# A recommendation model's embedding gather on one core: the rows that two other engines fetched singly go to the gather engine, and the one-hot table moves to the first parts

## The chip, the cores and the metric

The kernel runs on one core of one Trainium2 chip. The metric is the device time in microseconds (us), as the median of three runs; less is better. Engines are named as in the profile: PE is the tensor engine (PEld its weight loads), DVE the vector engine, ACT the scalar engine, POOL the GpSimd engine, SP the engine that here only issues transfers. A name with q (SPq, ACTq) is that engine's sequencer, which issues transfers.

## The reference

512 samples, 13 numerical features, 26 tables of 6250 rows with 128 float32 each. Everything is float32.

```python
emb = jax.vmap(lambda tab, idx: tab[idx])(tables, cat_features)      # 26 x 512 x 128
emb_btd = jnp.transpose(emb, (1, 0, 2))
wide_num = jax.nn.relu(numerical @ w_wide + b_wide)
linear_output = jnp.sum(emb_btd, axis=1) + wide_num
x = jnp.concatenate([numerical, emb_btd.reshape(512, 26 * 128)], axis=1)
x = jax.nn.relu(x @ W1 + b1)                                         # 3341 -> 256
x = jax.nn.relu(x @ W2 + b2)                                         # 256 -> 128
return jax.nn.sigmoid(x @ W3 + b3 + linear_output)                   # 512 x 128
```

An index beyond the table is clamped, a negative one is counted from the end. So each sample needs one row of each of the 26 tables, for the sum over the tables and for the first layer.

## The kernel before

The 512 samples are four chunks of 128. A tile (t, c) is the 128 rows that chunk c needs of table t, one row on each partition of `emb[:, t, c, :]`. Of the 26 x 4 = 104 tiles, the four of table 12 (`PICK_TABLE`) are never gathered; the other 100 are fetched, in three ways:

- POOL gathers 97 tiles, each by one indirect DMA (`gather`, L289) that takes its row numbers from a column of `row_idx`. The very first, tile (0, 0), takes them from `first_row`, which is computed ahead of the rest from a small transfer of its own.
- SP fetches tiles (0, 2) and (0, 3) row by row: `load_places` loads 32 byte offsets from `cat_byte` into registers, and `fetch_row` (L248) issues one DMA of 512 bytes for each row, 256 in all. They stand on SP's queue behind the four transfers of W1.
- ACT fetches tile (0, 1) in the same way, four rows (`ROWS_A_STEP`) after each of its copies, 128 in all.

**Parts.** The body works on `PARTS`, 46 pairs of tiles: for each of 23 tables (all but 12, 23 and 24) the part q = 0 with chunks 0 and 2, and the part q = 1 with chunks 1 and 3. Table 0 stands late in the list: part (0, 0) has index 36, part (0, 1) has index 43, since their rows come singly. POOL gathers in the order of the parts (`BODY_TILES`), and after them the eight tiles of the late tables 23 and 24, a pair for each chunk. It waits for nothing between gathers; `emb` holds every tile.

**One part.** PE waits for the part's gathers (and, before the change, for the single rows of a tile in `fetched`), and for DVE's sum of the part two before, and transposes both tiles into PSUM (`turn_part`, L340). ACT copies the result to `emb_t` (L591, `copied`), DVE adds it to `emb_sum` (L522, `added`), and PE multiplies `emb_t` by the table's two 128-column blocks of W1 (`sum_part`, L354). In float32 each product is two passes, so that a part is four matmul instructions for the sum and two for the transposes.

**Table 12** is read whole instead of gathered: 49 blocks of 128 rows (the last has 106) in `block_rows`, loaded by ACT in 13 transfers (`load_piece`, L235 and L239), 256 KB each. For each block DVE makes a one-hot matrix of 128 x 512 (`hot_block`, L509) in a ring of six, and PE multiplies the block by it and accumulates in one PSUM bank (`pick_block`, L363). The first one-hot waits for `pick_row`, which DVE computes from `pick_cat` (L496 to L502). `PICK_PARTS` says beside which parts the blocks run: `blocks(i)` spreads the 49 blocks over parts 2 to 37, one or two at each. ACT issues transfer i of the 13 after its copy of part i. After the last block ACT copies the bank (L594), and at part `PICK_END` (39) DVE adds it to the sum (L532) and PE multiplies it by W1 (`sum_picked`, L372).

The order on PE, which runs its instructions as written:

```python
turn_part(0)
for i in range(LAST):
    if i + 1 < LAST:
        turn_part(i + 1)
    for j in blocks(i):
        pick_block(j)
    if i + 1 < LAST:
        sum_part(i)
    if i == PICK_END:
        sum_picked()
```

**Late stage.** The eight late tiles are turned and multiplied one by one (`turn_tile` L394, `sum_tile` L403), and between them each chunk whose tiles are complete goes through layer 2 (L418), the sum over the tables (L413), layer 3 (L426), ACT's sigmoid (L613) and SP's store (L273).

Of the kernel before, what the change touches and what calls it, by code (L numbers as in the profile page):

```python
# [4 lines left out]

F32 = mybir.dt.float32
I32 = mybir.dt.int32
U8 = mybir.dt.uint8
ALU = mybir.AluOpType
ACT = mybir.ActivationFunctionType  # L10

P = 128
LATE_TABLES = (23, 24)
LATE = len(LATE_TABLES)
SLOTS = 6
BY_SYNC = [(0, 2), (0, 3)]
BY_SCALAR = [(0, 1)]
REGS = 32
ROWS_A_STEP = 4
PICK_TABLE = 12  # L20
PICK_RING = 6
PICK_PIECE = 4
# [3 lines left out]
def build(nc, num, cat, tables, w_wide, b_wide, W1, b1, W2, b2, W3, b3, out):  # L26
# [5 lines left out]
    K0 = NUM + 1  # L32
    BODY = T - LATE
    TILES = LATE * CH
    ROW = D * 4
    PER = V // P
    REST = V - PER * P
    BLOCKS = PER + 1
# [5 lines left out]

    assert all(t == 0 for t, c in BY_SYNC + BY_SCALAR)
    OTHERS = [t for t in range(1, T) if t not in LATE_TABLES and t != PICK_TABLE]
    PARTS = [(t, q) for t in OTHERS[:-4] for q in range(2)] + [(0, 0)]  # L50
    PARTS += [(t, q) for t in OTHERS[-4:-1] for q in range(2)] + [(0, 1)]
    PARTS += [(t, q) for t in OTHERS[-1:] for q in range(2)]
    LAST = len(PARTS)
    assert HALF == 2 and LAST == (BODY - 1) * 2 and PARTS[0][1] == 0 and PARTS[1][1] == 1


    PICK_PARTS = (2, LAST - 8)
    PICK_END = LAST - 7

    def tiles(i):  # L60
        t, q = PARTS[i]
        return [(t, q + 2 * j) for j in range(HALF)]
# [2 lines left out]
        lo, hi = PICK_PARTS  # L65
        return range((i - lo) * BLOCKS // (hi - lo), (i + 1 - lo) * BLOCKS // (hi - lo)) if lo <= i < hi else range(0)

    def rows_apart(t, c):
        return (t, c) in BY_SYNC + BY_SCALAR

    BODY_TILES = [(0, 0)] + [tile for i in range(LAST) for tile in tiles(i) if tile != (0, 0) and not rows_apart(*tile)]

    def part_of(t, c):
        return PARTS.index((t, c % 2))

    def by_pool(i):
        return sum(not rows_apart(t, c) for t, c in tiles(i))

    rows = tables.rearrange("t v d -> (t v) d")
    row_bytes = tables.bitcast(U8).rearrange("t v d -> t (v d)")  # L80

    ctx = ExitStack()
    with ctx:  # L83
# [40 lines left out]
        cat_lim = sb("cat_lim", [T * CH, P])  # L124
        cat_neg = sb("cat_neg", [T * CH, P])
        cat_row = sb("cat_row", [T * CH, P])
        cat_byte = sb("cat_byte", [T * CH, P], I32)
        base = sb("base", [P, T, CH], I32)
        row_idx = sb("row_idx", [P, T * CH], I32)

# [56 lines left out]
        cat_steps = sem("cat_steps")  # L187
        index_turned = sem("index_turned")
        rows_ready = sem("rows_ready")
        bytes_ready = sem("bytes_ready")  # L190
        fetched = {tile: sem(f"fetched{tile[0]}_{tile[1]}") for tile in BY_SYNC + BY_SCALAR}

        pick_cat_loaded = sem("pick_cat_loaded")
        blocks_loaded = [sem(f"blocks_loaded{i}") for i in range(PIECES)]
# [43 lines left out]
            else:  # L238
                eng.dma_start(block_rows[0:REST, PER, :], tables[PICK_TABLE, PER * P:V, :]).then_inc(blocks_loaded[i], 16)  # L239

        def load_places(eng, t, c, lo):
            regs = [eng.alloc_register(f"at{c}_{lo + i}") for i in range(REGS)]
            eng.load(regs, cat_byte[t * CH + c:t * CH + c + 1, lo:lo + REGS])
            return regs

        def fetch_row(eng, reg, t, c, b):
            at = eng.snap(reg, donate=True, min_val=0, max_val=(V - 1) * ROW)
            eng.dma_start(emb[b:b + 1, t, c, :].bitcast(U8), row_bytes[t:t + 1, bass.ds(at, ROW)]  # L248
                          ).then_inc(fetched[t, c], 16)

        block = ctx.enter_context(nc.Block())

        @block.sync
        def _(sp):
            with nc.allow_non_contiguous_dma(reason="one index for each partition"):
                sp.dma_start(first_cat[:, :], cat[0:1, 0:P].rearrange("a p -> p a")).then_inc(first_loaded, 16)
            for i, loaded in enumerate(w1_loaded):
                lo, hi = W1_CUTS[i], W1_CUTS[i + 1]
                sp.dma_start(w1[:, lo:hi, :], W1[NUM + lo * D:NUM + hi * D, :].rearrange("(t d) n -> d t n", d=D)
                             ).then_inc(loaded, 16)  # L260


            sp.wait_ge(bytes_ready, 1)
            for t, c in BY_SYNC:
                for lo in range(0, P, REGS):
                    regs = load_places(sp, t, c, lo)
                    for i in range(REGS):
                        fetch_row(sp, regs[i], t, c, lo + i)
                    del regs

            for c in range(CH):
                sp.wait_ge(y_ready, c + 1)
                sp.dma_start(out[chunk(c), :], y[:, c, :]).then_inc(stored, 16)  # L273
            sp.wait_ge(stored, 16 * CH)
# [30 lines left out]
        def _(pe):  # L305
# [24 lines left out]
                                ident[0:KH + 2, 0:KH + 2]).then_inc(vecs_turned, 1)  # L330

            def turn_part(i):
                if by_pool(i):
                    pe.wait_ge(gathered[i], 16 * by_pool(i))
                if i >= 2:
                    pe.wait_ge(added, i - 1)
                for j, (t, c) in enumerate(tiles(i)):
                    if (t, c) in fetched:
                        pe.wait_ge(fetched[t, c], 16 * P)
                    mm = nc.tensor.transpose(turn[i % 2][:, chunk(j)], emb[:, t, c, :], ident[:, :])  # L340
                mm.then_inc(turned, 1)

# [110 lines left out]
        def _(dve):  # L453
# [22 lines left out]
            nc.vector.tensor_tensor(row_idx[:, :], idx_bank[:, 0:T * CH], base[:, :, :].rearrange("p t c -> p (t c)"),  # L476
                                    ALU.add).then_inc(rows_ready, 1)

            nc.vector.tensor_scalar(cat_byte[:, :], cat_row[:, :], float(ROW), None, ALU.mult).then_inc(bytes_ready, 1)

            dve.wait_ge(num_turned, 1)
            nc.vector.tensor_copy(num_t[:, :], num_bank[0:K0, :]).then_inc(num_copied, 1)  # L482
            dve.wait_ge(wide_done, 1)
# [81 lines left out]
        @block.scalar  # L565
        def _(act):
            act.dma_start(cat_sb[:, :], cat.rearrange("t (c p) -> (t c) p", p=P)).then_inc(cat_loaded, 16)
            act.wait_ge(ones_ready, 1)
            act.dma_start(num_sb[:, :, 0:NUM], num.rearrange("(c p) k -> p c k", p=P)).then_inc(num_loaded, 16)
            act.dma_start(w1_num[:, :], W1[0:NUM, :]).then_inc(w1_num_loaded, 16)  # L570
            act.dma_start(w_wide_sb[0:NUM, :], w_wide).then_inc(small_loaded, 16)
            act.dma_start(w_wide_sb[NUM:K0, :], b_wide.unsqueeze(0)).then_inc(small_loaded, 16)
            act.dma_start(b3_sb[:, :], b3.partition_broadcast(P)).then_inc(small_loaded, 16)
            act.dma_start(vec_rows[0:KH, :], b1.rearrange("(k p) -> k p", p=P)).then_inc(small_loaded, 16)
            act.dma_start(vec_rows[KH:KH + 1, :], b2.unsqueeze(0)).then_inc(small_loaded, 16)
            act.dma_start(vec_rows[KH + 1:KH + 2, :], W3.rearrange("p a -> a p")).then_inc(small_loaded, 16)
            act.dma_start(w2[:, :, :], W2.rearrange("(k p) n -> p k n", p=P)).then_inc(small_loaded, 16)

            act.dma_start(pick_cat[:, :], cat[PICK_TABLE, :].partition_broadcast(P)).then_inc(pick_cat_loaded, 16)

            act.wait_ge(ident_steps, 2)
            nc.scalar.activation(table_warm[:, :], ident[0:1, 0:1], ACT.Sigmoid)

            act.wait_ge(bytes_ready, 1)
            places = [(t, c, b) for t, c in BY_SCALAR for b in range(P)]
            regs = []
            for i in range(LAST):
                act.wait_ge(turned, i + 1)
                if i >= SLOTS:
                    act.wait_ge(used, i - SLOTS + 1)  # L590
                nc.scalar.copy(emb_t[:, i % SLOTS, :], turn[i % 2][:, 0:HW]).then_inc(copied, 1)  # L591
                if i == PICK_PARTS[1] - 1:
                    act.wait_ge(hot_used, BLOCKS)
                    nc.scalar.copy(pick_t[:, :], pick_bank[:, :]).then_inc(pick_copied, 1)  # L594
                if i < PIECES:
                    load_piece(act, i)
                for t, c, b in places[i * ROWS_A_STEP:(i + 1) * ROWS_A_STEP]:
                    if b % REGS == 0:
                        regs = load_places(act, t, c, b)
                    fetch_row(act, regs.pop(0), t, c, b)  # L600

            def copy_tile(n):
                act.wait_ge(late_turned, n + 1)
                nc.scalar.copy(late_t[:, n, :], late_turn(n)).then_inc(late_copied, 1)  # L604

            def relu_h1_low(c):
                act.wait_ge(h1_low_done, c + 1)
                nc.scalar.activation(h1[:, 0, chunk(c)], first_chunk(0, c), ACT.Relu,
                                     bias=b1_col[:, 0:1]).then_inc(h1_low_ready, 1)

            def squash(c):
                act.wait_ge(final_done, c + 1)
                nc.scalar.activation(y[:, c, :], total_of(c), ACT.Sigmoid,  # L613
                                     bias=wide[:, c:c + 1]).then_inc(y_ready, 1)

            act.wait_ge(vecs_ready, 1)
            act.wait_ge(wide_ready, 1)
            for c in range(CH):
                copy_tile(c * LATE)
                if c >= 1:  # L620
                    relu_h1_low(c - 1)
                if c >= 2:
                    squash(c - 2)
                copy_tile(c * LATE + 1)
            relu_h1_low(CH - 1)
            squash(CH - 2)
            squash(CH - 1)
# [23 lines left out]
```

## Time and profile before

| | us |
|---|---|
| median of three runs | 136.65 (136.6 to 137.36) |
| the profiled execution's own time | 137.52 |
| its span | 135.7 |
| its TensorE clock, as granted | 0.997 |
| busy in the span: PE / POOL / DVE / ACT | 117.6 / 95.6 / 50.2 / 24.1 |

The span runs from the first to the last instruction of the profiled execution; the 1.8 us between it and that execution's own time lie around it. All rows below come from this one execution, so that sums from them stand against 137.52, and a difference is carried over to the median. Transfers that an engine's sequencer issues are not counted as busy.

### The profile page before, as it was taken

How to read it: one execution, taken by the hardware profiler on the slowest of the kernel's cores; microseconds unless marked ns; L12 is line 12 of the kernel's file. 1: busy time of each engine (PE TensorE's matmuls, PEld its weight loads, DVE VectorE, ACT ScalarE, POOL GpSimd, SP SyncE). 2: the span in 40 equal slices, each digit the busy share in tenths (PEclk: the TensorE clock that was granted, in tenths of full speed). 3: DMA queues.
4: the chain of work that ended last, by engine and by line, in shares of the span. 5: the costliest groups of instructions: out<-in, count | busy, mean ns of one | idle time of the engine just before them, and what ended most of it. 6: DMA issues, size and time to landing. Idle time of an engine off the chain costs nothing.

```text
span 135.7 us, 2276 instructions
## 1 busy us (share of the span) xinstructions
PE 117.6 (87%) x476; PEld 77.9 (57%) x476; DVE 50.2 (37%) x131; ACT 24.1 (18%) x65; POOL 95.6 (70%) x106
## 2 busy tenths in 40 slices
PE   0593669999999978899999899999989999869972
PEld 0353436666666635566665465656556578558861
DVE  2400723336234532235534153534343151324530
ACT  0130112112112211111212111211111041213522
POOL 3778778777778777777777777787877877777400
PEclk9999999999999999999999999999999999999998
DMA  3999977976657945745534523532422542421201
GB/s 80 309 308 288 282 183 188 140 197 168 196 80 187 144 63 61 53 55 57 51 66 51 54 61 42 53 68 41 51 62 51 46 73 40 51 65 46 75 19 41
DMA packets 11101, 14.07 MB, mean 104 GB/s; under 512 B 3164, under 2 KB 7871, under 8 KB 11087
## 3 DMA queue, kind: packets, MB, share of 16 engines
q0 software_dynamic: 3104, 6.36, 33.5%
q1 hardware_dynamic: 4624, 3.80, 9.6%
q10 hardware_dynamic: 3359, 3.76, 9.4%
q14 instruction: 10, 0.08, 0.2%
q8 instruction: 4, 0.07, 0.2%
HBM read 13.65 MB, written 0.26 MB: 103 GB/s over the span
## 4 chain that ended last, share of the span: by engine, by line
POOL 67%; issue 22%; DMA 4%; PE 3%; DVE 1%; POOLq 1%; ACT 0%; DVEq 0%
POOL emb L289 67%; DMA emb<-in_L_rec_tables,row_idx 3%; DMA first_cat<-in_r_cat_features 2%; POOLq L83 1%; PE first_layer L403 1%; PE first_layer L418 1%; PE total L426 1%; PE total L308 0%; ACT y L613 0%; PE turn L394 0%; DVE cat_row L472 0%; DVE row_idx L476 0%; PE total L413 0%; DVE first_row L464 0%; DVE first_lim L459 0%
## 5 line engine op out<-in xcount | busy, mean ns | idle before, releaser
L289 POOL DMA_INDIRECT emb<-in_L_rec_tables,row_idx x96 | 93.2, 970 | 29.4 <-issue 29.0
L354 PE MATMUL first_layer<-emb_t,w 128*128 128x256 f32 x184 | 49.8, 395 | 0.0
L363 PE MATMUL total<-hot,block_rows 128*128 128x512 f32 (+1 forms) x98 | 48.9, 603 | 0.0
L354 PEld LDWEIGHTS first_layer<-emb_t,w 128*128 128x128 f32 x184 | 35.8, 200 | 20.7 <-issue 17.8
L522 DVE TENSOR_TENSOR emb_sum<-turn,emb_sum 128x256 f32<-128x256 f32 x44 | 18.7, 425 | 61.3 <-ACT emb_t L591 61.2
L591 ACT COPY emb_t<-turn 128x256 f32<-128x256 f32 x46 | 17.2, 373 | 92.0 <-PE turn L340 74.2
L340 PE MATMUL turn<-ident,emb 128*128 128x128 f32 x92 | 19.3, 294 | 7.0 <-DMA emb<-in_L_rec_tables,row_idx 6.8
L509 DVE TENSOR_SCALAR hot<-pick_row,row_no 128x512 f32<-128x512 f32 x49 | 23.6, 503 | 0.0
L340 PEld LDWEIGHTS turn<-ident,emb 128*128 128x128 f32 x92 | 12.3, 147 | 15.9 <-DMA emb<-in_L_rec_tables,row_idx 12.4
L363 PEld LDWEIGHTS total<-hot,block_rows 128*128 128x128 f32 (+1 forms) x98 | 16.1, 194 | 6.2 <-issue 6.2
L403 PE MATMUL first_layer<-late_t,w 128*128 128x128 f32 x32 | 4.9, 280 | 0.0
L322 PE MATMUL first_layer<-num_t,w_num 13*128 13x256 f32 x8 | 3.8, 649 | 0.8 <-DVE num_t L482 0.8
L403 PEld LDWEIGHTS first_layer<-late_t,w 128*128 128x128 f32 x32 | 4.3, 194 | 0.2
L552 DVE TENSOR_TENSOR emb_sum<-turn,emb_sum 128x128 f32<-128x128 f32 x8 | 2.3, 291 | 5.1 <-ACT late_t L604 5.1
L308 PE MATMUL total<-ident,cat_row 104*128 104x104 f32 x1 | 0.4, 407 | 4.0 <-DVE cat_row L472 4.0
L326 PE MATMUL total<-w_wide_sb,num_t 14*128 14x1 f32 x8 | 1.9, 350 | 2.2 <-DMA w<-in_L_rec_W 2.2
L394 PE MATMUL turn<-ident,emb 128*128 128x128 f32 x8 | 2.5, 310 | 1.3 <-DMA emb<-in_L_rec_tables,row_idx 1.3
L322 PEld LDWEIGHTS first_layer<-num_t,w_num 13*128 13x128 f32 x8 | 2.5, 325 | 1.8 <-DVE num_t L482 1.3
L326 PEld LDWEIGHTS total<-w_wide_sb,num_t 14*128 14x128 f32 x8 | 1.8, 324 | 3.0 <-DMA w<-in_L_rec_W 3.0
L485 DVE TENSOR_SCALAR wide<-total,b_sb 128x4 f32<-128x4 f32 x1 | 0.2, 220 | 8.0 <-PE total L326 8.0
L604 ACT COPY late_t<-turn 128x128 f32<-128x128 f32 x8 | 2.1, 266 | 5.2 <-PE turn L394 5.2
L308 PEld LDWEIGHTS total<-ident,cat_row 104*128 104x128 f32 x1 | 0.2, 183 | 4.0 <-issue 4.0
(49 smaller groups left out, 33.6 us busy)
## 6 DMA issues: line engine op xcount, KB each, us to landing
emb<-in_L_rec_tables SPq DMA_DIRECT2D x256, 0.5 KB
block_rows<-in_L_rec_tables ACTq DMA_DIRECT2D x12, 256.0 KB, 6.2
w<-in_L_rec_W SPq DMA_DIRECT2D x2, 1152.0 KB, 13.6
emb<-in_L_rec_tables ACTq DMA_DIRECT2D x128, 0.5 KB
emb<-in_L_rec_tables,row_idx POOLq DMA_INDIRECT x96, 4.0
w<-in_L_rec_W SPq DMA_DIRECT2D x1, 768.0 KB, 5.4
w<-in_L_rec_W SPq DMA_DIRECT2D x1, 256.0 KB, 3.0
pick_cat<-in_r_cat_features ACTq DMA_DIRECT2D x1, 256.0 KB, 9.2
```

The source lines that it names most:

```text
L289: nc.gpsimd.indirect_dma_start(emb[:, t, c, :], None, rows, bass.IndirectOffsetOnAxis(ap=index, axis=0)).then_inc(landed, 16)
L322: nc.tensor.matmul(first_half(k, q), w1_num[:, chunk(k)], cols, start=True, stop=True)
L326: mm = nc.tensor.matmul(wide_cols[:, c:c + 1], num_t[:, chunk(c)], w_wide_sb[:, :], start=True, stop=True)
L340: mm = nc.tensor.transpose(turn[i % 2][:, chunk(j)], emb[:, t, c, :], ident[:, :])
L354: mm = nc.tensor.matmul(first_half(k, q), w1[:, t, chunk(k)], emb_t[:, i % SLOTS, :], start=False, stop=False, skip_group_check=True)
L363: mm = nc.tensor.matmul(pick_bank[:, :], block_rows[0:n, j, :], hot[0:n, j % PICK_RING, :], start=(j == 0), stop=(j == PER))
L394: nc.tensor.transpose(late_turn(n), emb[:, LATE_TABLES[g], c, :], ident[:, :]).then_inc(late_turned, 1)
L403: mm = nc.tensor.matmul(first_chunk(k, c), w1[:, LATE_TABLES[g], chunk(k)], late_t[:, n, :], start=False, stop=False, skip_group_check=True)
L509: nc.vector.tensor_scalar(hot[:, j % PICK_RING, :], pick_row[:, :], row_no[:, j:j + 1], None, ALU.is_equal).then_inc(hot_ready, 1)
L522: nc.vector.tensor_tensor(emb_sum[:, q, :], turn[i % 2][:, 0:HW], emb_sum[:, q, :], ALU.add).then_inc(added, 1)
L552: nc.vector.tensor_tensor(sum_chunk(c), late_turn(n), sum_chunk(c), ALU.add).then_inc(late_added, 1)
L591: nc.scalar.copy(emb_t[:, i % SLOTS, :], turn[i % 2][:, 0:HW]).then_inc(copied, 1)
```

## The change

All 100 tiles are gathered by POOL; the single rows by SP and ACT are gone, with their registers, byte offsets (`cat_byte`, one DVE instruction at L479) and semaphores. Table 0 goes back to the head of the parts, so `PARTS` is in order of tables. The 13 transfers of table 12 are issued by ACT one after the other, ahead of its first copy, and the 49 blocks run beside parts 1 to 12 (four each, five at one of them); `sum_picked` comes after part 14.

```diff
-BY_SYNC = [(0, 2), (0, 3)]
-BY_SCALAR = [(0, 1)]
-REGS = 32
-ROWS_A_STEP = 4
...
-    OTHERS = [t for t in range(1, T) if t not in LATE_TABLES and t != PICK_TABLE]
-    PARTS = [(t, q) for t in OTHERS[:-4] for q in range(2)] + [(0, 0)]
-    PARTS += [(t, q) for t in OTHERS[-4:-1] for q in range(2)] + [(0, 1)]
-    PARTS += [(t, q) for t in OTHERS[-1:] for q in range(2)]
+    OTHERS = [t for t in range(T) if t not in LATE_TABLES and t != PICK_TABLE]
+    PARTS = [(t, q) for t in OTHERS for q in range(2)]
...
-    PICK_PARTS = (2, LAST - 8)
-    PICK_END = LAST - 7
+    PICK_PARTS = (1, 13)
+    PICK_END = 14
...
-    BODY_TILES = [(0, 0)] + [tile for i in range(LAST) for tile in tiles(i) if tile != (0, 0) and not rows_apart(*tile)]
+    BODY_TILES = [tile for i in range(LAST) for tile in tiles(i)]
...
-            sp.wait_ge(bytes_ready, 1)
-            for t, c in BY_SYNC:
-                for lo in range(0, P, REGS):
-                    regs = load_places(sp, t, c, lo)
-                    for i in range(REGS):
-                        fetch_row(sp, regs[i], t, c, lo + i)
-                    del regs
...
-                if by_pool(i):
-                    pe.wait_ge(gathered[i], 16 * by_pool(i))
+                pe.wait_ge(gathered[i], 16 * HALF)
...
-                    if (t, c) in fetched:
-                        pe.wait_ge(fetched[t, c], 16 * P)
...
-            nc.vector.tensor_scalar(cat_byte[:, :], cat_row[:, :], float(ROW), None, ALU.mult).then_inc(bytes_ready, 1)
...
-            act.wait_ge(bytes_ready, 1)
-            places = [(t, c, b) for t, c in BY_SCALAR for b in range(P)]
-            regs = []
+            for i in range(PIECES):
+                load_piece(act, i)
             for i in range(LAST):
                 act.wait_ge(turned, i + 1)
...
-                if i < PIECES:
-                    load_piece(act, i)
-                for t, c, b in places[i * ROWS_A_STEP:(i + 1) * ROWS_A_STEP]:
-                    if b % REGS == 0:
-                        regs = load_places(act, t, c, b)
-                    fetch_row(act, regs.pop(0), t, c, b)
```

## Rows read from the trace of the kernel before

**Rows 1.** The page, share of the chain that ended last, by engine.

```profile
POOL 67%; issue 22%; DMA 4%; PE 3%; DVE 1%; POOLq 1%; ACT 0%; DVEq 0%
```

**Rows 2.** Chain that ended last, in order of time: the landing of the last gather.

```profile
126.30 3.47 DMA emb<-in_L_rec_tables,row_idx
```

**Rows 3.** Timeline of POOL: start us, us, instruction, idle before and releaser.

```profile
3.57 1.11 POOL L289 DMA_INDIRECT emb<-in_L_rec_tables,first_row  x1 [1.50 <-DVE first_row L464]
5.10 0.94 POOL L289 DMA_INDIRECT emb<-in_L_rec_tables,row_idx  x1 [0.41 <-DVE row_idx L476]
...
125.06 0.94 POOL L289 DMA_INDIRECT emb<-in_L_rec_tables,row_idx  x1 [0.30 <-issue]
126.30 0.94 POOL L289 DMA_INDIRECT emb<-in_L_rec_tables,row_idx  x1 [0.30 <-issue]
```

**Rows 4.** Waits of PE: engine, line, waited for: us in total, times, longest.

```profile
PE turn L340 <- DMA emb<-in_L_rec_tables,row_idx: 6.8, 9, 1.4
```

**Rows 5.** Costliest groups: count, busy us, mean ns, idle before; then min/median/max ns.

```profile
L289 POOL DMA_INDIRECT emb<-in_L_rec_tables,row_idx x96 | 93.2, 970 | 29.4 <-issue 29.0
...
L289 POOL DMA_INDIRECT emb<-in_L_rec_tables,row_idx x96: 940/944/1203, 5.1 to 126.3; - x96
```

**Rows 6.** Gathers (L289) by stretches: us, POOL busy, count, granted clock, DMA share, GB/s.

```profile
40.20:48.50 8.30, 6.44 (x6) 1.00 0.80 151
103.70:127.30 23.60, 17.92 (x19) 1.00 0.34 55
```

**Rows 7.** The one-hot group of DVE, and two of its instructions beside a gather.

```profile
L509 DVE TENSOR_SCALAR hot<-pick_row,row_no 128x512 f32<-128x512 f32 x49 | 23.6, 503 | 0.0
...
45.11 0.87 DVE L509 TENSOR_SCALAR hot<-pick_row,row_no 128x512 f32<-128x512 f32 x2
45.60 1.20 POOL L289 DMA_INDIRECT emb<-in_L_rec_tables,row_idx  x1 [0.30 <-issue]
```

**Rows 8.** Timeline of SP, its single rows (the stretch of 256 issues).

```profile
7.13 103.40 SPq L248 DMA_DIRECT2D emb<-in_L_rec_tables  x256
```

**Rows 9.** Timeline of ACT: the warm-up activation and the first copy.

```profile
7.61 0.20 ACT L582 ACTIVATE table_warm<-ident 1x1 f32<-1x1 f32 x1
15.02 0.37 ACT L591 COPY emb_t<-turn 128x256 f32<-128x256 f32 x1 [7.21 <-PE turn L340]
```

**Rows 10.** Windows: PE, PEld, DVE, ACT, POOL busy us, granted clock, DMA share, GB/s.

```profile
15.00:20.00 5.00, 2.55 (x7) 1.65 (x8) 2.51 (x6) 0.75 (x2) 3.91 (x4) 1.00 0.95 229
20.00:25.00 5.00, 5.00 (x12) 3.34 (x13) 2.25 (x6) 0.74 (x2) 3.81 (x4) 1.00 0.73 173
115.00:120.00 5.00, 3.36 (x18) 2.30 (x17) 1.27 (x3) 1.12 (x3) 3.78 (x4) 1.00 0.38 53
125.00:130.00 5.00, 3.92 (x30) 3.30 (x30) 2.09 (x7) 2.14 (x7) 1.89 (x2) 1.00 0.22 56
```

**Rows 11.** Timeline of PE, transposes that open a part, and that of the seventh late tile.

```profile
32.41 0.38 PE L340 MATMUL turn<-ident,emb 128*128 128x128 f32 x2
34.35 0.38 PE L340 MATMUL turn<-ident,emb 128*128 128x128 f32 x2
37.15 0.38 PE L340 MATMUL turn<-ident,emb 128*128 128x128 f32 x2
...
114.65 0.38 PE L340 MATMUL turn<-ident,emb 128*128 128x128 f32 x2
115.74 0.38 PE L340 MATMUL turn<-ident,emb 128*128 128x128 f32 x2
...
127.56 0.33 PE L394 MATMUL turn<-ident,emb 128*128 128x128 f32 x1
```

**Rows 12.** Timeline of PE, the start of the body and one sum later.

```profile
16.71 1.91 PE L354 MATMUL first_layer<-emb_t,w 128*128 128x256 f32 x4
19.84 0.69 PE L340 MATMUL turn<-ident,emb 128*128 128x128 f32 x2 [1.22 <-DMA emb<-in_L_rec_tables,row_idx]
...
26.80 1.03 PE L354 MATMUL first_layer<-emb_t,w 128*128 128x256 f32 x4
```

More of the change, by code:

```diff
@@ L7 @@
 I32 = mybir.dt.int32
-U8 = mybir.dt.uint8
 ALU = mybir.AluOpType
@@ L43, in build @@
     assert LATE == 2 and B == CH * P and D == P and H2 == P and KH == 2 and T * CH <= P and W1_CUTS[-1] == T
-    assert all(t == 0 for t, c in BY_SYNC + BY_SCALAR)
-    OTHERS = [t for t in range(1, T) if t not in LATE_TABLES and t != PICK_TABLE]
-    PARTS = [(t, q) for t in OTHERS[:-4] for q in range(2)] + [(0, 0)]
-    PARTS += [(t, q) for t in OTHERS[-4:-1] for q in range(2)] + [(0, 1)]
-    PARTS += [(t, q) for t in OTHERS[-1:] for q in range(2)]
+    OTHERS = [t for t in range(T) if t not in LATE_TABLES and t != PICK_TABLE]
+    PARTS = [(t, q) for t in OTHERS for q in range(2)]
     LAST = len(PARTS)
-    assert HALF == 2 and LAST == (BODY - 1) * 2 and PARTS[0][1] == 0 and PARTS[1][1] == 1
-    PICK_PARTS = (2, LAST - 8)
-    PICK_END = LAST - 7
+    assert HALF == 2 and LAST == (BODY - 1) * 2 and PARTS[0] == (0, 0)
+    PICK_PARTS = (1, 13)
+    PICK_END = 14
     def tiles(i):
@@ L66, in blocks @@
         return range((i - lo) * BLOCKS // (hi - lo), (i + 1 - lo) * BLOCKS // (hi - lo)) if lo <= i < hi else range(0)
-    def rows_apart(t, c):
-        return (t, c) in BY_SYNC + BY_SCALAR
-    BODY_TILES = [(0, 0)] + [tile for i in range(LAST) for tile in tiles(i) if tile != (0, 0) and not rows_apart(*tile)]
+    BODY_TILES = [tile for i in range(LAST) for tile in tiles(i)]
     def part_of(t, c):
         return PARTS.index((t, c % 2))
-    def by_pool(i):
-        return sum(not rows_apart(t, c) for t, c in tiles(i))
     rows = tables.rearrange("t v d -> (t v) d")
-    row_bytes = tables.bitcast(U8).rearrange("t v d -> t (v d)")
     ctx = ExitStack()
@@ L189, in build @@
         rows_ready = sem("rows_ready")
-        bytes_ready = sem("bytes_ready")
-        fetched = {tile: sem(f"fetched{tile[0]}_{tile[1]}") for tile in BY_SYNC + BY_SCALAR}
         pick_cat_loaded = sem("pick_cat_loaded")
@@ L239, in load_piece @@
                 eng.dma_start(block_rows[0:REST, PER, :], tables[PICK_TABLE, PER * P:V, :]).then_inc(blocks_loaded[i], 16)
[L241 to L249, printed above, removed]
         block = ctx.enter_context(nc.Block())
```

2 lines of the change are left out of this document (removed).

## The prediction

> **What bounds the kernel now.** I read the chain that ended last first: by engine it is POOL 67% and issue 22% [rows 1]. In order of time it is one gather after another, from the first ones to the one at 126.30 us, then that gather's landing and PE's late stage [rows 2]. So I went to POOL's timeline: each gather is 0.94 us with 0.30 us of issue before it, from 5.10 us on, and the only waits are the first two (1.50 us for `first_row`, 0.41 us for `row_idx`) [rows 3]. POOL waits for no other engine after 5.10 us; its end is its own count of gathers. Then I asked whether PE is a second bound. Its waits say no: the transposes waited for landed gathers 9 times, 6.8 us in all [rows 4], so PE catches up with POOL, and it waits for the last tile too. The span is therefore 126.30 us to the last gather's start plus 9.4 us behind it (135.7 - 126.3): 3.5 us of landing [rows 2] and 5.9 us of products, sigmoid and stores.
>
> **The price of one gather.** Of the 96 gathers with `row_idx` the median is 944 ns and the mean 970 ns [rows 5]. Undisturbed, one costs 0.944 + 0.302 us = 1.246 us (29.0 us of issue over 95 gaps is 0.305). The 19 from 103.7 us on show it: 17.92 us busy, 0.943 each [rows 6]. The rest of the mean, 93.2 - 96 x 0.944 = 2.6 us in all, is in some 18 stretched gathers of up to 1.20 us. They lie where DVE makes one-hots: the gather at 45.60 us took 1.20 us beside the pair of one-hots at 45.11 us [rows 7], six gathers from 40.2 to 48.5 us took 6.44 us (1.07 each), and none of the 19 after the last one-hot (103 us) is stretched [rows 6].
>
> **Three tiles more on POOL.** The change gives POOL tiles (0, 1), (0, 2) and (0, 3). They are gathered second to fourth, nothing on POOL waits for more than before, and all later gathers move back by 3 x 1.25 = 3.75 us. The last gather then starts at 126.3 + 3.75 = 130.05 us. Both ends for three gathers: 3 x 1.246 = 3.74, and 3 x (1.203 + 0.305) = 4.5 if all three were as long as the longest; early gathers stand before the first one-hot, so I take 3.75.
>
> **What goes from SP and ACT.** SP issued its 256 rows from 7.13 us over 103.4 us [rows 8], so they were complete before the last parts, and the stores need SP only from 126 us on. ACT's 128 issues stood between its copies, and PE did not wait for a copy. Taking both away frees nothing that the end waits for: nothing. The DVE instruction for `cat_byte` is 0.2 us behind `row_idx`, off the path. What could come back is in a rival below: between 0 (POOL's undisturbed pitch is the same with and without single rows) and 2.6 + 1.0 us.
>
> **The 13 loads ahead of the first copy.** ACT is done with its warm-up activation at 7.8 us and its first copy comes at 15.02 us, after 7.21 us of idle [rows 9]. Thirteen issues of about 0.4 us are 5 us, so the first copy is not delayed; without that cover it would be late by these 5 us, and they would still lie under PE's slack (below). The 3.2 MB compete with W1 and the early gathers: the 16 DMA engines moved 229 GB/s from 15 to 20 us and 173 from 20 to 25 [rows 10], at a DMA share near 1 and then 0.73. At some 230 GB/s they add about 14 us of traffic, so the first piece and the first gathers may come 1 to 3 us later to PE. POOL doesn't wait for landings.
>
> **49 blocks beside parts 1 to 12.** Prices from PE's timeline: transposes to transposes is 1.09 us with no block (114.65 to 115.74), 1.94 with one (32.41 to 34.35), 2.80 with two (34.35 to 37.15) [rows 11]. A part is 1.09, a block 0.86 us. Twelve parts with 49 blocks are 12 x 1.09 + 49 x 0.86 = 55.2 us. PE began the body in earnest at 19.84 us, and its first products were slow (1.91 us for four against 1.03 later) [rows 12], which costs some 3 us. So part 13 begins at about 20 + 55 + 3 = 78 us, and from there PE does a part in 1.09 us while POOL delivers one in 2.5. The tiles of part 13 + n land at about 3.6 + 2.5 x (14 + n) + 4 + 1 (a share of the stretches) = 43.6 + 2.5n us; PE reaches it at 78 + 1.09n. They meet at n = 24, part 37, near 105 us, nine parts before the body's end. `sum_picked` (1.9 us) goes in there as well and moves the meeting to part 38 or 39. So PE has about 9 us to spare at the end of the body, and the change of place costs nothing. DVE has four one-hots of 0.48 us and one sum of 0.43 us for each of these parts, 2.4 us of 4.5: it isn't a bound either. Bounds: 0, and +3.1 us by a denser one-hot stretch (second rival).
>
> **The sum.** 135.7 + 3.75 = 139.45 us of span; with the 1.8 us around it 141.3 us against 137.52 of the profiled execution. On the median of 136.65 us that is 140.4 us, 2.7% slower.
>
> **Rivals.**
>
> *PE's clock falls in the slack.* From about 105 us on PE has 1.09 us of work in each 2.5. The thinnest stretch of the present body, 115 to 120 us, is 3.36 of 5 us busy, and no slow products follow. Against that, from 15 to 20 us PE was busy 2.55 of 5 us and its products ran at the pace of the lower level, 1.2 GHz, though the column of granted clock reads 1.00; they became fast only after 20 to 25 us, 5.00 of 5 busy [rows 10, 12]. A body at 44% lies outside both. Doubled, a part of 1.09 us still fits in 2.5. But the late stage is 3.92 of 5 us busy [rows 10] at the fast pace; if its first 5 us were slow, PE would have 7.8 us of work for them, be 2.9 us late, and win back about 1 us in the remaining 5: 1.9 us at the end, so 142.3. From the point that the slow pace reaches into the late stage it decides. The Trainium skill ("TensorE: Matmul & The Clock Gate", section "HAM oscillation — how this bites in real kernels") says the same in general: gaps in the stream of matmuls let the clock fall back to half, and the next burst starts slow. Here the gap after each part would be 1.4 us, and gaps of 1.4 us [rows 4] did not do it so far.
>
> *The dense one-hots stretch more gathers.* Beside parts 1 to 12 DVE makes 49 one-hots in 55 us, 0.89 per us; from 40.2 to 48.5 us it made 7 in 8.3, and there each gather was longer by 0.13 us [rows 6]. Some 44 gathers fall in the stage: 44 x 0.13 = 5.7 us in place of today's 2.6, +3.1, so 143.5. I take no change instead, since the count of one-hots is the same, 49, and each costs POOL 2.6/49 = 0.05 us. The Trainium skill ("SBUF — State Buffer", section "Who interferes with whom") has a rule for it: DVE's two-port instructions and POOL's descriptor writing lock each other out of a shared port pair for a whole instruction. Its rule with 44 gathers, of which 43% start inside a one-hot (49 x 0.48 of 55 us) and wait half of one, gives an estimate of 4.5 us; by the trace it was 2.6, and the rule makes before and after alike.
>
> *The single rows were slowing POOL, and it speeds up without them: not slower.* Place: the gathers' stretches and the last landing. If the 2.6 us were the doing of the 384 row transfers, and the last landing were the 2.5 us of the gather at 125.06 (its transpose is at 127.56 [rows 11]) and not 3.5, the change would be 3.75 - 2.6 - 1.0 = +0.15: 136.8 us. It decides from a gain of 3.75 / 99 = 0.038 us for each gather. Against it: SP issued rows until 110.5 us, but no gather after 103.7 is stretched, and the pitch at 5.10 us, before the first row, is that of the end [rows 3, 6, 8].
>
> *PE becomes the bound.* It would need 9 us more of lateness before part 45: pieces that come late, or a slow clock through the stage of the blocks. If the 3 us of slow start were 15, PE would end the body 3 us behind POOL: 143.4. At 5.00 of 5 us busy from 20 us on, the pace became fast at once [rows 10], so I give it little.
>
> **Chances.** Forecast 0.66, clock 0.14, dense one-hots 0.08, PE as the bound 0.05, POOL faster without the rows 0.07. The range: from 139.2 (the forecast less 1.2, if a third of what the third rival could give back came, or the last landing were short) to 143.2, which takes in the clock and nearly all of the dense one-hots. A measurement of this kernel tells about 1% (1.4 us) from no change: slower by over 1% 0.93, within 1% 0.05, faster by over 1% 0.02; the last two are the third rival's.
>
> **What would show it.** L289 with 99 gathers of `row_idx`, busy near 96 us (99 x 0.944 + 2.6), the last one starting at 130 us, nothing but issue before them; the chain that ended last still POOL's; PE idle about half the time from 105 us to the late stage, waiting for landed gathers; a part with four blocks in 4.5 us; the slices of PE full from 20 to 78 us. Wrong would make it: a last gather well before 129 us (the single rows did cost POOL), L289 busy over 98 us (dense one-hots), products of over 0.27 us each in the late stage (clock), or no waits for gathers in parts 38 to 45 (PE the bound).

## The result, and the profile after

The changed kernel takes 140.83 us in the median of ten runs, against 136.96 us for the kernel before in as many: ratio 1.029, 95% interval 1.026 to 1.033, so 2.9% slower, 3.9 us. The profiled execution took 140.77 us, with a span of 138.9 us, 3.2 us longer than before. The medians lie 0.6 us further apart than the two profiled executions, since that of the kernel before (137.52 us) was 0.56 us above its own median of ten; the rows below account for the 3.2 us.

The gathers first: their group on the page, and the first and the last of them on POOL's timeline (start us, us, instruction, idle before).

```profile
POOL 67%; issue 22%; DMA 3%; PE 3%; DVE 1%; POOLq 1%; ACT 0%; DVEq 0%
...
L250 POOL DMA_INDIRECT emb<-in_L_rec_tables,row_idx x99 | 95.4, 964 | 30.3 <-issue 29.9
```

```profile
129.45 0.94 POOL L250 DMA_INDIRECT emb<-in_L_rec_tables,row_idx  x1 [0.30 <-issue]
...
132.16 0.33 PE L352 MATMUL turn<-ident,emb 128*128 128x128 f32 x1 [0.23 <-DMA emb<-in_L_rec_tables,row_idx]
```

The chain has the shape of [rows 1]. There are 99 gathers with `row_idx` where [rows 5] have 96, and the last begins at 129.45 us where [rows 3] have 126.30: 3.15 us later. Three gathers at 0.944 + 0.302 us are 3.74; the 0.6 us between is in the stretched gathers, 95.4 - 99 x 0.944 = 1.9 us in place of 2.6. The last tile was turned 2.7 us after its gather began, 0.8 less than before. That 0.8 us was given back at the very end, in what SP waits for when the program closes (line, waited for: us in total, times, longest). First the kernel before, then the changed one:

```profile
SPq L83 <- DMA out<-y: 1.4, 1, 1.4
SPq L83 <- PEq L83: 0.2, 1, 0.2
```

```profile
SPq L66 <- PEq L66: 1.2, 1, 1.2
SPq L66 <- DMA out<-y: 1.2, 1, 1.2
```

SP waited 1.2 us for PE's sequencer in place of 0.2. So 3.15 - 0.8 + 1.0 = 3.35, less 0.2 for the stores, is the 3.2 us of the spans. (What this wait stands for is open; see the end of the part on why the prediction was right.)

PE's side is told by windows (PE, PEld, DVE, ACT, POOL busy us, granted clock, DMA share, GB/s), which answer to [rows 10]:

```profile
30.00:40.00 10.00, 10.00 (x34) 5.56 (x33) 4.95 (x11) 0.95 (x3) 7.56 (x9) 1.00 0.32 63
...
95.00:100.00 5.00, 5.00 (x29) 4.27 (x28) 2.04 (x5) 1.79 (x5) 3.78 (x5) 1.00 0.31 47
100.00:105.00 5.00, 4.62 (x27) 3.71 (x26) 1.76 (x5) 1.49 (x4) 3.78 (x5) 1.00 0.48 61
105.00:110.00 5.00, 2.41 (x13) 1.50 (x11) 0.87 (x3) 0.75 (x2) 3.78 (x5) 0.94 0.32 47
110.00:115.00 5.00, 3.66 (x10) 2.66 (x11) 0.56 (x2) 0.75 (x2) 3.78 (x5) 0.50 0.52 59
115.00:120.00 5.00, 5.00 (x15) 3.67 (x13) 1.14 (x3) 0.74 (x2) 3.78 (x5) 0.53 0.30 45
120.00:125.00 5.00, 3.12 (x17) 2.38 (x17) 0.85 (x2) 0.93 (x3) 3.78 (x5) 1.00 0.39 61
```

PE is full up to 103 us, then reaches POOL and stands idle half the time (2.41 of 5 us). After that the granted clock falls to 0.50, that is 1.2 GHz, between 110 and 119 us, and is back at 2.4 GHz before the late stage. The timeline shows both paces of one and the same four products:

```profile
107.34 1.03 PE L312 MATMUL first_layer<-emb_t,w 128*128 128x256 f32 x4
110.61 0.69 PE L298 MATMUL turn<-ident,emb 128*128 128x128 f32 x2 [2.23 <-DMA emb<-in_L_rec_tables,row_idx]
111.08 1.91 PE L312 MATMUL first_layer<-emb_t,w 128*128 128x256 f32 x4
```

ACT's queue is the third place. Its timeline at the start, where [rows 9] had a warm-up and then nothing up to the first copy:

```profile
5.93 1.84 ACTq L215 DMA_DIRECT2D block_rows<-in_L_rec_tables  x3
7.80 6.17 ACTq L215 DMA_DIRECT2D block_rows<-in_L_rec_tables  x9
14.00 1.20 ACTq L219 DMA_DIRECT2D block_rows<-in_L_rec_tables  x1
15.25 0.65 ACT L546 COPY emb_t<-turn 128x256 f32<-128x256 f32 x2 [7.89 <-PE turn L298]
```

The 13 issues took from 5.93 to 15.20 us. That is 9.3 us, 0.7 each, and the first copy comes the moment they are out. PE waited 0.7 us for it.

### The profile page after: what moved, and what is told of

It reads as the page before. It is cut to its first block, busy times and chain, and to the rows that moved or that the text cites. A ratio compares the mean times of both kernels' runs of the same rounds, so it can differ in the third digit from the quotient of the medians.

```text
span 138.9 us, 1493 instructions
## 1 busy us (share of the span) xinstructions
PE 120.5 (87%) x476; PEld 80.6 (58%) x476; DVE 52.9 (38%) x130; ACT 24.0 (17%) x65; POOL 97.8 (70%) x109
## 4 chain that ended last, share of the span: by engine, by line
POOL 67%; issue 22%; DMA 3%; PE 3%; DVE 1%; POOLq 1%; ACT 0%; DVEq 0%
POOL emb L250 67%; DMA emb<-in_L_rec_tables,row_idx 2%; DMA first_cat<-in_r_cat_features 2%; POOLq L66 1%; PE first_layer L361 1%; PE first_layer L376 1%; PE total L384 1%; PE total L269 0%; ACT y L562 0%; PE turn L352 0%; DVE cat_row L430 0%; DVE row_idx L434 0%; PE total L371 0%; DVE first_row L422 0%; DVE first_lim L417 0%
## 5 line engine op out<-in xcount | busy, mean ns | idle before, releaser
L250 POOL DMA_INDIRECT emb<-in_L_rec_tables,row_idx x99 | 95.4, 964 | 30.3 <-issue 29.9
L312 PE MATMUL first_layer<-emb_t,w 128*128 128x256 f32 x184 | 51.6, 407 | 0.7 <-ACT emb_t L546 0.7
L321 PE MATMUL total<-hot,block_rows 128*128 128x512 f32 (+1 forms) x98 | 46.6, 620 | 0.0
L312 PEld LDWEIGHTS first_layer<-emb_t,w 128*128 128x128 f32 x184 | 35.0, 206 | 10.0 <-issue 6.8
L465 DVE TENSOR_SCALAR hot<-pick_row,row_no 128x512 f32<-128x512 f32 x49 | 24.7, 510 | 25.1 <-PE total L321 24.7
L546 ACT COPY emb_t<-turn 128x256 f32<-128x256 f32 x46 | 17.1, 373 | 90.8 <-PE turn L298 90.8
L321 PEld LDWEIGHTS total<-hot,block_rows 128*128 128x128 f32 (+1 forms) x98 | 18.6, 200 | 19.4 <-issue 17.8
L298 PEld LDWEIGHTS turn<-ident,emb 128*128 128x128 f32 x92 | 13.2, 152 | 14.5 <-DMA emb<-in_L_rec_tables,row_idx 8.9
```

Source lines behind the costliest of these rows:

```text
L250: nc.gpsimd.indirect_dma_start(emb[:, t, c, :], None, rows, bass.IndirectOffsetOnAxis(ap=index, axis=0)).then_inc(landed, 16)
L312: mm = nc.tensor.matmul(first_half(k, q), w1[:, t, chunk(k)], emb_t[:, i % SLOTS, :], start=False, stop=False, skip_group_check=True)
L321: mm = nc.tensor.matmul(pick_bank[:, :], block_rows[0:n, j, :], hot[0:n, j % PICK_RING, :], start=(j == 0), stop=(j == PER))
L465: nc.vector.tensor_scalar(hot[:, j % PICK_RING, :], pick_row[:, :], row_no[:, j:j + 1], None, ALU.is_equal).then_inc(hot_ready, 1)
```

## The experiments

All ratios are to the kernel before on the same chip; an interval is a 95% one.

### The two parts of the change, each alone

**rows_to_pool.** In the changed kernel:

```diff
-    PICK_PARTS = (1, 13)
-    PICK_END = 14
+    PICK_PARTS = (2, LAST - 8)
+    PICK_END = LAST - 7
```

and the loads go back behind ACT's copies.

> One part of the change alone: the three tiles go to POOL and table 0 to the head of the parts, but table 12's blocks stay beside parts 2 to 37 and its loads stay after ACT's copies. Theory (POOL's count of gathers sets the end): +3.75 us on the kernel before, ratio 1.027, the same as the whole change within 0.5 us; 2.6 us of stretched gathers as before; PE's clock does not fall, and that makes no difference. Rival (the early blocks cost something of their own, by a fallen clock or by denser one-hots): this one is faster than the whole change by 1 to 3 us.

Measured: 1.033 (1.028 to 1.037), last gather at 129.81 us. The tiles alone make the whole loss. The intervals of this kernel and of the changed one overlap (0.3% between the ratios), so no gain or cost of the early blocks is seen. One thing was not as expected: the clock fell here too, at 120 us, so it isn't the early blocks that let it fall.

**blocks_early.** In the kernel before:

```diff
-    PICK_PARTS = (2, LAST - 8)
-    PICK_END = LAST - 7
+    PICK_PARTS = (1, 13)
+    PICK_END = 14
...
+            for i in range(PIECES):
+                load_piece(act, i)
             act.wait_ge(bytes_ready, 1)
...
-                if i < PIECES:
-                    load_piece(act, i)
```

> The other part alone: single rows by SP and ACT stay, POOL gathers 97 tiles, but the 13 loads stand ahead of ACT's first copy and the 49 blocks beside parts 1 to 12. Theory: no change, ratio 0.995 to 1.005, last gather at 126.3 us within 0.8, although PE will stand half idle from about 100 us on and its granted clock may fall there. Rival (dense one-hots stretch gathers): L289 busy up to 3 us more than 93.2. Rival (clock): up to 2 us longer at the end. Rival (ACT's rows of tile (0, 1), four after each copy, come too late because ACT's early copies are now 4.5 us apart): the part that needs them (index 43) is still 32 parts behind, so 0.

Measured: six runs from 142.1 to 148.7 us, median 146.9 against 137.35. I had expected no change, and none of my rivals was it. Even the fastest of them is 4.7 us above the median of the kernel before, so there is a loss; its size differs from run to run. The last gather began at 125.90 us, no later than before, so POOL had no part in it. The page of its profiled execution (144.7 us, 2.6 us above the fastest) names another chain, and ACT's timeline shows why:

```profile
PE 60%; ACTq 31%; issue 4%; ACT 3%
```

```profile
7.39 9.43 ACTq L235 DMA_DIRECT2D block_rows<-in_L_rec_tables  x9
16.85 1.32 ACTq L239 DMA_DIRECT2D block_rows<-in_L_rec_tables  x1
18.28 0.37 ACT L593 COPY emb_t<-turn 128x256 f32<-128x256 f32 x1 [11.05 <-PE turn L340]
20.56 8.50 ACTq L248 DMA_DIRECT2D emb<-in_L_rec_tables  x4
29.10 0.37 ACT L593 COPY emb_t<-turn 128x256 f32<-128x256 f32 x1 [10.45 <-issue]
...
94.00 1.21 ACTq L248 DMA_DIRECT2D emb<-in_L_rec_tables  x4
95.31 0.37 ACT L593 COPY emb_t<-turn 128x256 f32<-128x256 f32 x1 [1.01 <-PE turn L340]
```

Two things hold ACT's copies. Four single rows, 1.21 us elsewhere, took 8.50 us right behind the 13 loads (whose issues took 12.4 us here, from 5.80 to 18.17 us), and the second copy waited for them 10.45 us. And after the blocks, where PE has only 1.09 us of work for a part, ACT has a copy and four rows, from one copy to the next 1.38 us. PE can no longer run at its own pace to catch up.

**early_no_act_rows** and **early_loads_between** take these apart. The first leaves out ACT's rows from blocks_early:

```diff
-                for t, c, b in places[i * ROWS_A_STEP:(i + 1) * ROWS_A_STEP]:
-                    if b % REGS == 0:
-                        regs = load_places(act, t, c, b)
-                    fetch_row(act, regs.pop(0), t, c, b)
```

> blocks_early without ACT's rows: SP still fetches its two tiles, nothing fetches tile (0, 1), and PE transposes tile (0, 0) in its place (that chunk's rows of table 0 are left out). Theory after blocks_early (its 5 to 10 us are ACT's: issues that back up behind the 13 loads hold its copies, and later four rows after each copy make a part 1.38 us in place of PE's 1.09): they vanish, ratio to the kernel before 0.99 to 1.01, POOL the chain that ended last, last gather at 126.3. Rival (the early blocks themselves, or SP's rows beside them, cost it): still over 1.03.

Measured: 0.999 (0.996 to 1.002), last gather at 126.21 us. All of the loss was in ACT's rows beside early blocks; the early blocks by themselves cost nothing, with SP's rows beside them.

The second keeps the rows and puts the loads back behind the copies. Against the kernel before this is left, and the 13th load stands ahead of ACT's copy of table 12's bank, which waits for all its blocks:

```diff
-    PICK_PARTS = (2, LAST - 8)
-    PICK_END = LAST - 7
+    PICK_PARTS = (1, 13)
+    PICK_END = 14
```

> blocks_early, but each of the 13 loads stands after ACT's copy of a part again, as in the kernel before. It splits the two costs. If only the backed-up issues held ACT, the stall of some 8.5 us at the start is gone and PE reaches POOL again: ratio 0.99 to 1.01. If the 1.38 us a part count as well: part 13 at about 78 us, 19 parts at 1.38 us and two register loads of 2 us make part 32 at 108 us, the rest at 1.09 us end the body near 123 us, level with POOL (123.7): ratio 1.00 to 1.015. Over 1.03 would say that neither is the cause.

Measured: four runs of 141.6, 141.9, 144.0 and 145.3 us; the profiled execution, whose trace is read here, took 141.9 us, 1.033 of the median before. By the letter of my expectation neither cause would be right. The trace shows the steps of 1.38 us nonetheless, and three errors in that sum.

The stall of 8.5 us at the start is gone (no copy waits for issues longer than 3.8 us), and the steps of 1.38 us are there, from the copy at 80.85 us for part 13 to that at 113.3. First, the nineteen parts took 32.5 us where I had 30, since two register loads with their rows hold a copy for 3.7 and 3.4 us. Second, part 13 came 3 us later than I had it; 2.2 us of that is PE's wait for the first rows of table 12, which are loaded only behind ACT's first copy here; that load was issued at 15.31 us, ahead of ACT's first single row. Third, 123.7 us is where POOL's 100 gathers let PE end the body; this kernel has 97, and in the kernel before PE begins the body's last four products at 121.18 us. Here that is 6.7 us later:

```profile
98.20 0.37 ACT L591 COPY emb_t<-turn 128x256 f32<-128x256 f32 x1 [1.01 <-PE turn L340]
98.28 1.21 ACTq L248 DMA_DIRECT2D emb<-in_L_rec_tables  x4
99.58 0.37 ACT L591 COPY emb_t<-turn 128x256 f32<-128x256 f32 x1 [1.01 <-PE turn L340]
101.85 1.44 ACTq L248 DMA_DIRECT2D emb<-in_L_rec_tables  x4
103.39 0.37 ACT L591 COPY emb_t<-turn 128x256 f32<-128x256 f32 x1 [3.44 <-issue]
```

```profile
PE total L363 <- DMA block_rows<-in_L_rec_tables: 2.2, 1, 2.2
...
127.84 1.03 PE L354 MATMUL first_layer<-emb_t,w 128*128 128x256 f32 x4
```

From there to the end of the span it is 12.3 us in place of 14.5, since the late stage no longer runs at the pace of its gathers, so the span is 4.4 us longer. These 4.4 us are the pace and the late start together; without the 3 us of late start some 1.5 us would be left for the pace, an estimate from these rows. What the stall of blocks_early adds is not shown: its fastest run, 142.1 us, is 0.5 us above the fastest one here, and the runs of both kernels spread widely, with the stall and without it.

### Do the single rows slow POOL?

**no_single_rows.** The kernel before without `fetch_row` on SP and ACT:

```diff
                     if (t, c) in fetched:
-                        pe.wait_ge(fetched[t, c], 16 * P)
+                        c = 0
+                        pe.wait_ge(gathered[part_of(0, 0)], 16)
```

> The kernel before without any single row: nothing fetches tiles (0, 1), (0, 2) and (0, 3); PE transposes tile (0, 0) in their place, so the sums of table 0 are left out for three chunks. 97 gathers. Theory: the 384 row transfers cost POOL nothing, so ratio 0.995 to 1.003, L289 busy near 93.2 us, and the stretched gathers stay, since they are DVE's doing. Rival (the row transfers slow the gathers or the last landing): 2 to 3.6 us faster, L289 busy near 90.6 us.

Measured: 1.0005 (0.9975 to 1.0035), the gathers 92.9 us busy. No cost of the 384 transfers is seen, and one of over 0.5 us lies outside the interval; the rival that would have made the change harmless is out.

### What stretches a gather?

**six_one_hots.** In the changed kernel:

```diff
                 if j >= PICK_RING:
-                    dve.wait_ge(hot_used, j - PICK_RING + 1)
+                    return
...
-                pe.wait_ge(hot_ready, j + 1)
+                pe.wait_ge(hot_ready, min(j + 1, PICK_RING))
```

> The changed kernel, but DVE makes only the first six of the 49 one-hots and PE uses these over and over, so table 12's rows are left out for all but 768 of its rows. Theory (DVE's one-hots stretch POOL's gathers): 95.4 us of L250 fall to 99 x 0.944 = 93.5 to 93.8, the last gather starts 1.6 to 1.9 us earlier than 129.45, the time is 1.2% lower than the changed kernel's (ratio to the kernel before 1.015 to 1.018). Rival (the stretches come from transfers or by chance): L250 stays at 95.4, ratio 1.029.

Measured: 1.015 (1.012 to 1.018), L250 94.1 us in place of 95.4. Three gathers are still stretched, all from 15.1 to 19.3 us. One-hots do stretch gathers.

**two_input_one_hots.** In the kernel before:

```diff
-nc.vector.tensor_scalar(hot[:, j % PICK_RING, :], pick_row[:, :], row_no[:, j:j + 1], None, ALU.is_equal
+nc.vector.tensor_tensor(hot[:, j % PICK_RING, :], pick_row[:, :], row_no[:, j:j + 1].to_broadcast([P, B]), ALU.is_equal
```

> The kernel before, but each one-hot is made by an instruction with two inputs (pick_row and the row number, broadcast) in place of one input and a scalar. Its inputs and its values are the same; it will take about 0.69 us (as the two-input L502) in place of 0.48. Theory (it is the fast one-input form that holds POOL up; the Trainium skill says so of forms that use both ports of the pair, and that two inputs collide only with POOL's reads): the stretched gathers go, L289 from 93.2 to near 90.7 us, the time 1.5 to 2.5 us less, ratio 0.982 to 0.99. Rival (any one-hot from SBUF holds POOL up, the longer the more): L289 93.2 to 95, ratio 1.00 to 1.015.

Measured: 1.025 (1.021 to 1.030), L289 94.8 us. The theory fell: with two inputs from SBUF the gathers are stretched more (1.25 us for one at 29.37 us, 1.38 us for the longest), by 1.6 us in all. The profiled execution, 138.95 us, is the fastest of six and the median is 140.42, so the gathers of a middling run may be stretched further; no trace shows one. The rule that I had leaned on is the Trainium skill's ("SBUF — State Buffer", section "Who interferes with whom"): a DVE instruction with two SBUF inputs collides with a GpSimd instruction that reads SBUF. A gather reads its row numbers from `row_idx` in SBUF, so it may well be such an instruction; that this read is what collides is argued, not shown.

**psum_one_hots.** The kernel before, with DVE's one input in PSUM, in a bank that is free until the late stage:

```diff
-        pick_row = sb("pick_row", [P, B])
...
         pick_bank = total[0]
+        pick_row = total[1]
```

> The kernel before, but pick_row lies in the second PSUM bank of the sums, which is free until the late stage, so that DVE's one-hots (still one input and a scalar) read PSUM and only write SBUF. After two_input_one_hots (two inputs from SBUF: L289 94.8 us, slower), theory: what holds POOL up is DVE's use of SBUF ports beyond one read and one write, so here the stretched gathers go: L289 from 93.2 to 90.6 to 91, last gather 2 to 2.6 us earlier, ratio 0.982 to 0.99. Rival (any longer one-hot that writes SBUF holds POOL up): L289 93 to 95 and ratio 1.00 to 1.02.

Measured: 0.980 (0.976 to 0.984), 134.87 us in the median against 137.57. The gathers' group, and the one-hots' own line (count: min/median/max ns, first and last start):

```profile
L289 POOL DMA_INDIRECT emb<-in_L_rec_tables,row_idx x96 | 90.8, 945 | 29.4 <-issue 29.0
```

```profile
L509 DVE TENSOR_SCALAR hot<-total,row_no x49: 740/743/751, 16.6 to 102.1; 128x512 f32<-128x512 f32 x49
```

A one-hot now takes 743 ns in place of 478, and only one gather is stretched (1.13 us, at 15.09 us), before the first one-hot at 16.6 us: 90.8 us for 96 is 0.945 each. The last gather begins at 123.90 us, 2.4 us earlier. Slower DVE instructions made a faster kernel, since POOL is the bound and DVE has room (61.6 us busy). The Trainium skill ("SBUF — State Buffer", section "Who interferes with whom") states that a DVE instruction with at most one SBUF input and outside the two-port modes uses only its own ports and does not contend with GpSimd. The trace agrees, 0.945 us. That the ports are the reason is argued: no run has a one-hot as slow as this one with its single input in SBUF, so the place of the input and the form of the instruction are not taken apart. This version is faster than both kernels.

**after_psum_one_hots.** The same edit on the changed kernel.

> The same edit on the changed kernel (100 gathers, blocks beside parts 1 to 12). Theory: L250 from 95.4 to 93.5 us, as in six_one_hots (94.1) or better, ratio to the kernel before 1.012 to 1.02, if the granted clock that falls before the late stage does not take part of it back. Rival as in psum_one_hots: ratio 1.03 or more.

Measured: 1.010 (1.006 to 1.014), L250 93.4 us, last gather at 127.43 us. Against psum_one_hots it has three gathers more and nothing stretched in either: 127.43 - 123.90 = 3.53 us, and 138.92 - 134.87 = 4.05 us in the medians.

### The clock, and PE's reserve

**rows_to_pool_warm.** After the transposes of a part from index 42 on:

```diff
                 mm.then_inc(turned, 1)
+                if i > PICK_END + 2:
+                    nc.tensor.matmul(total[1][:, :], ident[:, :], w1[:, 0:2, :].rearrange("p t n -> p (t n)"), start=True, stop=True)
```

> rows_to_pool with one unused product of 512 columns (0.86 us, two passes) on PE after the transposes of each part from index 42 on, into a PSUM bank that is free then; nothing is left out. Theory (in rows_to_pool the clock fell to half at 120 us and reached the late stage, and its times spread from 140.8 to 142.7 for that): granted clock 1.00 to the end, PE no longer behind at the last tile, times 140.3 to 141.0 with less spread, 0.3 to 1 us below rows_to_pool. Rival (the spread is something else): as rows_to_pool, or the product's own 0.86 us on top.

Measured: 1.030 (1.026 to 1.034), 141.36 us against 141.51, granted clock 1.00 to the end. Inconclusive on the time: its gathers were stretched by 1 us more in the profile (L250 96.6 us), which covers what the clock could give. The runs lie closer together, 141.1 to 142.0.

**after_psum_warm** repeats it where no gather is stretched, in parts 37 to 45.

> after_psum_one_hots with one unused product of 512 columns on PE after the transposes of each of parts 37 to 45; nothing is left out. rows_to_pool_warm kept the clock up but its gathers happened to be stretched by 1 us more, so its time could not tell; here no gather is stretched. In after_psum_one_hots the clock fell at 119 us and PE was behind at the last tile, turned 3.7 us after its gather began. Theory (that lateness is the fallen clock's): granted clock 1.00, the last tile turned 2.5 to 3.5 us after its gather began, 0.2 to 1.1 us faster, ratio to the kernel before 1.002 to 1.009. Rival (the late stage is as long anyway, or the added products delay it): 1.01 or more.

Measured: 1.012 (1.007 to 1.016), median 138.92 us, the same as without. The mechanism is there and its worth is not. The two transposes of the last tile, without the added products and with them:

```profile
131.09 0.27 PE L352 MATMUL turn<-ident,emb 128*128 128x128 f32 x1
```

```profile
130.44 0.33 PE L354 MATMUL turn<-ident,emb 128*128 128x128 f32 x1
```

With gathers at 127.43 and 127.85 us these are 3.7 and 2.6 us after the gather. The clock kept up makes PE 1.1 us sooner, and the end of the span comes no sooner after the last gather's start: 9.37 and 9.45 us. At the end SP waited 1.4 us for PE's sequencer where it had waited 0.2.

**sixteen_fewer.** In the changed kernel (the wait for the gathers of these tables goes as well):

```diff
+LEFT_OUT = (5, 10, 15, 20)
...
+                if t in LEFT_OUT:
+                    continue
...
-                    mm = nc.tensor.transpose(turn[i % 2][:, chunk(j)], emb[:, t, c, :], ident[:, :])
+                    mm = nc.tensor.transpose(turn[i % 2][:, chunk(j)], emb[:, 0 if t in LEFT_OUT else t, c, :], ident[:, :])
```

> The changed kernel with 84 gathers: the tiles of tables 5, 10, 15 and 20 are left out, and PE transposes table 0's tiles in their places. Last gather 16 x 1.25 = 20 us earlier, at 109.5 us. If PE had no work of its own the time would fall by 20 us, ratio 0.883. Theory (PE could end the body of the changed kernel at some 112 us, against 124.5 now, as it reached POOL at 103 us with nine parts to go): PE becomes the bound, the time falls by 12 to 14 us, ratio 0.925 to 0.945, and the granted clock stays at 1.00. Rival (PE has more to spare): below 0.91.

Measured: 0.919 (0.913 to 0.926), 126.27 us. The last gather begins at 109.52 us, 20 us earlier as worked out, but the time falls by 0.110 of some 137 us, 15 us. The chain that ended last is PE's:

```profile
PE 84%; DMA 6%; DVE 4%; ACTq 3%; ACT 1%; issue 1%
```

PE begins the last four products of the body at 111.8 us, as forecast, against 124.5 us in the changed kernel. The ratio is a little below my span of 0.925, since the late stage no longer runs at the pace of its gathers: 12.0 us from there to the end of the span in place of 14.4.

## Why the prediction was right, point by point

The forecast was 140.4 us on 136.65, 2.7% slower; measured were 2.9%. The mechanism is the one it named, POOL's count of gathers, and rows_to_pool, no_single_rows and after_psum_one_hots show it: three tiles cost 3.2 to 4.2 us, with late blocks, with early ones and without stretched gathers, and the rows they replace cost nothing that can be seen. That the totals agree so closely is in part luck: the gathers cost 0.6 us less than the sum had, and the median of the kernel before stood at 136.65 us when the forecast was made and at 136.96 us when it was tested.

- *Price and place of three gathers.* 3.75 us forecast, 3.15 measured at the last gather. The pitch was right; the stretches were 0.7 us less and not the same. They depend on how one-hots and gathers happen to meet (1.9 us in the changed kernel, 2.1 in rows_to_pool, 3.1 with the added products).
- *Landing and end.* Taken as unchanged; the landing was 0.8 us shorter and SP's wait for PE's sequencer 1.0 us longer. They cancelled, which nothing in my sum foresaw; what stays open below says why this may be more than chance.
- *The 13 loads.* The mis-sized term: 5 us forecast, 9.3 measured. The cover was used up to the last, and it was enough only because the issues began at 5.93 us, beside the warm-up, where the forecast counted from the warm-up's end at 7.8; PE waited 0.7 us for a copy, inside its slack. I had taken the time of an issue that stands by itself between copies for that of one in a batch. A busy share of the DMA engines is not what makes it longer: in the kernel before, the issue at 15.04 us took 0.34 us with that share at 0.95 [rows 10]. That it is ACT's own transfers ahead of it is argued, not shown.
- *Blocks beside parts 1 to 12.* From part to part with four blocks it was 30.35 to 34.86 us, 4.51 (forecast 4.53). PE first waited for POOL again at 103.7 us (forecast 105). Its reserve at the end of the body is 12.7 us by sixteen_fewer (124.5 - 111.8), where I had 9.
- *"Taking both away frees nothing."* Right for these two kernels, and incomplete. The two parts of the change are tied: early blocks with ACT's rows in place cost 4.3 us and more. So the removal of the rows is what makes the early blocks harmless. Priced one edit at a time I would have passed blocks_early as free; my expectation for it did.
- *The clock.* The rival's mechanism came and not its price. The clock fell at 110 us in the slack that I had named, and was back before the late stage. The Trainium skill ("TensorE: Matmul & The Clock Gate", section "HAM oscillation — how this bites in real kernels") has gaps in PE's work drop the clock. The trace agrees, 0.50 from 110 to 115 us. In rows_to_pool, six_one_hots and after_psum_one_hots it was low later too and reached the late stage; after_psum_warm shows 1.1 us less lateness without it and no shorter time.
- *Dense one-hots.* They did not stretch more: 0.89 one-hots per us and 1.9 us in all, below the kernel before. The price per gather that I took from 40.2 to 48.5 us was from too few. The rival's other estimate, 4.5 us, was more than twice the measured 1.9 as well; 13 gathers were stretched, the longest to 1.19 us.
- *PE as the bound* didn't come; sixteen_fewer shows how far off it was. Of the slow start that rival had one reading wrong: in the kernel before, the products were not fast at once from 20 us on, but from 25.7 us.

What stays open: why SP waits 1.0 us more for PE's sequencer at the end of some kernels (0.2 us in the kernel before and after_psum_one_hots, 1.2 to 1.4 in the changed one, rows_to_pool and after_psum_warm), and how long the stall of blocks_early is in an average run. On the first the spans say something. In ten of the eleven kernels whose end is POOL's, the end of the span comes 9.1 to 9.5 us after the last gather's start, whether the last tile was turned 2.6 or 3.7 us after it; only in six_one_hots, where it was turned 4.1 us after it, is it 9.8. So a second thing that follows the last gather may set the end, and an earlier PE would then wait for it. No run shows what it is.

## What to carry to other kernels

Where one engine's instructions follow one another without a wait, an instruction more or less is worth its pitch, and work elsewhere that stays within its slack is worth nothing until that engine stops being the bound. So look there for what makes its own instructions longer: here DVE's one-hots did, and putting their input into PSUM, which made each of them half as long again, took 2% off. And price a moved step against what stands on the same queue: an engine that issues transfers between its copies may be hidden at one pace of the consumer and be the bound at another.

## What the runs showed of the hardware that I had not expected

- An issue of a transfer by ACT is 0.34 to 0.37 us where it stands between two copies, also with the DMA engines' share at 0.95, but 0.7 us in the mean of 13 in a row at the start of the changed kernel, and four single rows right behind such a batch took 8.5 us in place of 1.2 in the trace of blocks_early.
- A gather of 128 rows is held up by one-input one-hots that read SBUF (0.478 us each, L289 93.2 us), more by two-input ones (0.685 us each, L289 94.8 us), and not at all by longer ones that read PSUM (0.743 us each, L289 90.8 us).
- TensorE's clock fell to 1.2 GHz after a stretch in which PE was busy 2.41 of 5 us, and came back in one in which it was busy 5.00 of 5 us at the slow pace. In after_psum_one_hots it stayed at 2.4 GHz through a stretch of 2.84 of 5 us, from 110 to 115 us, and fell only at 119 us.
